# The kv products of three units in eight moved from VectorE to ScalarE and GpSimd in an attention kernel

**Trace summary.** How to read it: one execution, slowest core, us unless ns; L and a number is a source line. 1 busy time by engine, 2 the same in 40 slices (tenths; PEclk the granted TensorE clock), 3 DMA queues, 4 the chain that set the end, 5 groups by cost and what they waited for, 6 DMA issues and landing times.

```text
span 3747.6 us, 85456 instructions
## 1 busy us (share of the span) xinstructions
PE 3113.9 (83%) x31299; PEld 2257.7 (60%) x31299; DVE 3356.4 (90%) x8653; ACT 1529.3 (41%) x2103; POOL 1958.3 (52%) x1776
## 2 busy tenths in 40 slices
PE   5888878888888575888888888888888888888888
PEld 2333333333333364777777777777777777777777
DVE  5999999999999658999999999999999999999996
ACT  3333333333323123444444444444444444444443
POOL 3666666666666302555455555554555545555554
PEclk8999999999999867999999999999999999999999
DMA  3111111111110110000000000000000000000000
GB/s 103 29 43 36 31 45 42 36 31 36 39 43 26 55 48 18 13 17 11 17 15 13 17 11 17 17 11 17 11 17 17 11 17 14 14 17 11 17 15 10
DMA packets 87813, 94.28 MB, mean 25 GB/s; under 512 B 13376, under 2 KB 80864, under 8 KB 87104
## 3 DMA queue, kind: packets, MB, share of 16 engines
q1 hardware_dynamic: 87744, 93.39, 8.3%
HBM read 55.60 MB, written 25.17 MB: 22 GB/s over the span
## 4 chain that ended last, share of the span: by engine, by line
DVE 33%; PE 15%; issue 8%; DVEq 6%; ACT 0%; POOL 0%; DMA 0%; POOLq 0%
DVE i L1564 6%; DVE uh L1624 4%; DVE vl L1629 4%; DVE stage L1637 4%; DVE vl L1627 4%; DVE s L1555 3%; DVEq L1628 3%; DVE vl L1630 3%; PE ps_s L1472 3%; DVE ecode L1594 2%; PE ps_h L1493 2%; PE ps_h L1494 2%; PE ps_h L1495 2%; PE ps_o L1519 2%; DVEq L1595 2%
## 5 line engine op out<-in xcount | busy, mean ns | idle before, releaser
L1380 POOL TENSOR_TENSOR gp<-stage,gp 128x512 f16<-128x512 f32 x512 | 893.0, 1744 | 956.3 <-ACT gp L1431 956.3
L336 POOL TENSOR_TENSOR prod<-state,q_s 128x512 f32<-128x512 f32 x512 | 659.9, 1290 | 446.6 <-DVE state L631 439.0
L1493 PE MATMUL ps_h<-ext,down_t 128*128 128x128 f16 x4096 | 783.9, 231 | 3.5 <-ACT stage L1422 2.2
L1494 PE MATMUL ps_h<-ext,down_t 128*128 128x128 f16 x4096 | 783.6, 231 | 0.0
L1495 PE MATMUL ps_h<-ext,down_t 128*128 128x128 f16 x4096 | 783.4, 231 | 0.0
L1431 ACT ACTIVATE gp<-stage 128x512 f16<-128x512 f32 x512 | 322.0, 629 | 1052.4 <-DVE stage L1637 1052.4
L631 DVE TENSOR_TENSOR_SCAN state<-fb,carry,kv 128x512 f32<-128x512 f32 x512 | 650.7, 1273 | 19.6 <-POOL prod L336 19.6
L795 PE MATMUL o_ps<-prod,red 128*128 128x512 f32 x1024 | 567.5, 637 | 104.5 <-DVE og L568 102.4
L1519 PE MATMUL ps_o<-up_s,gp 128*128 128x256 f16 x2048 | 576.3, 281 | 45.0 <-DVE ey L1644 41.6
L1520 PE MATMUL ps_o<-up_s,gp 128*128 128x256 f16 x2048 | 575.0, 281 | 0.0
L1521 PE MATMUL ps_o<-up_s,gp 128*128 128x256 f16 x2048 | 571.4, 279 | 0.0
(11 more groups left out here) (221 smaller groups left out, 5212.7 us busy)
## 6 DMA issues: line engine op xcount, KB each, us to landing
v_s<-v_p SPq DMA_DIRECT2D x192, 64.0 KB, 2.0
x_in<-in_L_attn_x SPq DMA_DIRECT2D x16, 512.0 KB, 3.9
x_res<-in_L_attn_x SPq DMA_DIRECT2D x16, 512.0 KB, 3.8
x2t_dram<-x2t SPq DMA_DIRECT2D x16, 512.0 KB, 3.0
x_dram<-x SPq DMA_DIRECT2D x16, 512.0 KB, 4.0
exs<-x2t_dram SPq DMA_DIRECT2D x64, 128.0 KB, 2.1
ext<-x2t_dram SPq DMA_DIRECT2D x64, 128.0 KB, 2.0
ex<-x_dram SPq DMA_DIRECT2D x64, 128.0 KB, 2.2
```

Source lines behind the costliest of these rows:

```text
L336: nc.gpsimd.tensor_tensor(prod[:, u % NPROD, :], state[:, u % NS, :], q_s[b][:, u // D, :], ALU.mult).then_inc(s_prod, 1)
L1380: nc.gpsimd.tensor_tensor(gp[i][:, 1, :, ts], gh[i][:, j], gp[i][:, 0, :, ts], ALU.subtract).then_inc(s_gl, 1)
L1493: nc.tensor.matmul(out_k, down_t[:, 0, c, l, :], xt[i][:, 0, c, :], start=c == 0, stop=False)
L1494: nc.tensor.matmul(out_k, down_t[:, 0, c, l, :], xt[i][:, 1, c, :], start=False, stop=False)
```

**Timings so far.**

| what | value |
|---|---|
| time, median of 3 (lowest, highest) | 3750.22 us (3749.32, 3751.56) |
| profiled execution: its own time, its span in the profile | 3749.47 us, 3747.6 us |
| busy share of the span: TensorE, VectorE, ScalarE, GpSimd | 83%, 90%, 41%, 52% |
| scans of the attention (L631): count, busy, mean of one | 512, 650.7 us, 1273 ns |
| kv products (L621): count, busy, mean of one | 512, 350.5 us, 687 ns |
| prod products (L336): count, busy, mean of one | 512, 659.9 us, 1290 ns |

**Computes.**

```python
x = x + attn(layernorm(x));  x = x + experts(layernorm(x))

# attn, b = 2, n = 4096, e = 256, H = 16 heads of D = 16
q = silu(x @ Wq); k = silu(x @ Wk); v = x @ Wv        # each (b, n, H, D)
f = sigmoid(x @ Wf1 @ Wf2);  g = sigmoid(x @ Wg1 @ Wg2)
def step(S, qkvf):                                    # S is (b, H, D, D)
    S = f[..., :, None] * S + k[..., :, None] * v[..., None, :]
    return S, einsum('bhk,bhkv->bhv', q, S)           # q scaled by D ** -0.5
og = scan(step, 0, tokens) * g
out = (og * rsqrt(mean(og * og, -1) + 1e-5) * norm_weight) @ Wo
```

**Patch.** In units with u % 8 in (3, 5, 7), 12 of the 32 of a tile, ScalarE copies the spread value from PSUM to a buffer v_e in SBUF (`lift`), and GpSimd multiplies it by k into kv_p (`away_kv`), right behind the prod of three units earlier. VectorE's scan then reads kv_p, and VectorE makes kv only for the other 20 units. Both new buffers hold two units. Spread u + 2 waits for the copy where unit u is one of the 12. ScalarE's program, which was a plain sequence of pieces, now goes by unit number, with the copies at their units. The experts and the folding are unchanged.

```diff
@@ -46,6 +46,9 @@
 NS = 8
 NPROD = 8
 LAG = 6
+AWAY = (3, 5, 7)
+NS_AWAY = UNITS // 8 * len(AWAY)
+NS_HERE = UNITS - NS_AWAY
...
+        v_e = sb("v_e", [P, 2, TILE])
+        kv_p = sb("kv_p", [P, 2, TILE])
...
+        def away(u):
+
+            return u % 8 in AWAY
+
+        def aways(n, u):
+
+            return n * NS_AWAY + sum(away(v) for v in range(u))
+
+        def heres(n, u):
+
+            return n * NS_HERE + sum(not away(v) for v in range(u))
...
+            def away_kv(n, b, u):
+
+                a = sum(away(v) for v in range(u))
+                pool.wait_ge(s_ve, aways(n, u) + 1)
+                if a >= 2 or not none_before(n):
+                    m, v = (n, [w for w in range(u) if away(w)][-2]) if a >= 2 else (
+                        n - 1, [w for w in range(UNITS) if away(w)][a - 2])
+                    pool.wait_ge(s_scan, m * UNITS + v + 1)
+                nc.gpsimd.tensor_tensor(kv_p[:, a % 2, :], v_e[:, a % 2, :], k_s[b][:, u // D, :], ALU.mult).then_inc(s_kvp, 1)
...
             def heavy(n, b, tail, head):
                 for u in range(UNITS):
 
@@ -337,6 +366,10 @@
                                             ALU.mult).then_inc(s_prod, 1)
                     if head and u == 0:
                         head_rstd(n + 1)
+                    if u == 0:
+                        pool.wait_ge(s_ppfree, n * PP_STEPS + 9)
+                    if u + 3 < UNITS and away(u + 3):
+                        away_kv(n, b, u + 3)
                     if head and u in (13, 14):
                         rest(n + 1, u - 13)
                     if head and u in (18, 19):
@@ -384,21 +417,21 @@
...
-            def gates(n, b):
-                for g in range(EG):
-                    evac(n, b, 9 + g, f_s[b][:, g, :], ACT.Sigmoid)
-                for g in range(EG):
-                    evac(n, b, 11 + g, g_s[b][:, g, :], ACT.Sigmoid)
+            def gates(n, b, k):
+                evac(n, b, 9 + k, (f_s if k < EG else g_s)[b][:, k % EG, :], ACT.Sigmoid)
+
+            def lift(n, u):
+
+                act.wait_ge(s_vb, n * UNITS + u + 1)
+                a = sum(away(v) for v in range(u))
+                if a >= 2 or not none_before(n):
+                    act.wait_ge(s_kvp, aways(n, u) - 1)
+                nc.scalar.activation(v_e[:, a % 2, :], vb[u % 2][:], ACT.Copy).then_inc(s_ve, 1)
...
             def during(n, b, tail, head):
 
+                for u in range(UNITS):
+                    if away(u):
+                        lift(n, u)
+                    if head and u == 0:
+                        head_norm(n + 1)
+                    if head and u in (4, 5):
+                        turned(n + 1, 1 - b, u - 4)
+                    if tail and u == 6:
+                        tail_sq(n - 1, 1)
+                    if tail and u == 8:
+                        tail_rms(n - 1)
+                    if head and u in (9, 11):
+                        values(n + 1, 1 - b, (u - 9) // 2)
+                    if head and u == 16:
+                        second_part(n + 1)
+                    if u == 17:
+                        forget(n, b, 1)
+                        if head:
+                            narrow(n + 1, 1 - b)
+                    if head and u in (19, 21):
+                        query(n + 1, 1 - b, (u - 19) // 2)
+                    if u == 22:
+                        tail_sq(n, 0)
+                    if head and u in (23, 27):
+                        keys(n + 1, 1 - b, (u - 23) // 4)
+                    if tail and u == 24:
+                        tail_norm(n - 1)
+                    if tail and u in (26, 27):
+                        tail_x2t(n - 1, u - 26)
+                    if head and u >= 28:
+                        gates(n + 1, 1 - b, u - 28)
                 if head:
-                    head_norm(n + 1)
-                if tail:
-                    tail_sq(n - 1, 1)
-                if head:
-                    turned(n + 1, 1 - b)
-                if tail:
-                    tail_rms(n - 1)
-                if head:
-                    values(n + 1, 1 - b)
-                    second_part(n + 1)
-                forget(n, b, 1)
-                if head:
-                    query(n + 1, 1 - b, 0)
-                    query(n + 1, 1 - b, 1)
-                if tail:
-                    tail_norm(n - 1)
-                tail_sq(n, 0)
-                if head:
-                    keys(n + 1, 1 - b, 0)
-                if tail:
-                    tail_x2t(n - 1)
-                if head:
-                    keys(n + 1, 1 - b, 1)
-                    gates(n + 1, 1 - b)
                     forget(n + 1, 1 - b, 0)
...
+            def products(n, u):
+
+                a = sum(away(v) for v in range(u)) % 2
+                if away(u):
+                    dve.wait_ge(s_kvp, aways(n, u) + 1)
+                    return kv_p[:, a, :]
+                dve.wait_ge(s_kv, heres(n, u) + 1)
+                return kv[:, u % 2, :]
+
             def scan(n, b, u):
-                dve.wait_ge(s_kv, n * UNITS + u + 1)
+                made = products(n, u)
                 if u % D == 0:
                     dve.wait_ge(s_fb, n * EG + u // D + 1)
                 if u >= NS or not none_before(n):
 
                     dve.wait_ge(s_prod, n * UNITS + u - NS + 1)
                     dve.wait_ge(s_carry, n * CARRIES + (u - NS) // 4 + 1)
-                nc.vector.tensor_tensor_scan(state[:, u % NS, :], fb[:], kv[:, u % 2, :],
+                nc.vector.tensor_tensor_scan(state[:, u % NS, :], fb[:], made,
                                              carry[b][:, u:u + 1], ALU.mult, ALU.add).then_inc(s_scan, 1)
...
@@ -641,7 +700,7 @@
                 dve.wait_ge(s_ppfree, n * PP_STEPS + 11)
                 kv_mult(n, b, 0)
                 for u in range(UNITS):
-                    if u + 1 < UNITS:
+                    if u + 1 < UNITS and not away(u + 1):
                         kv_mult(n, b, u + 1)
                     scan(n, b, u)
...
             def spread(n, b, u):
 
+                m, v = (n, u - 2) if u >= 2 else (n - 1, u - 2 + UNITS)
                 if u >= 2 or not none_before(n):
-                    pe.wait_ge(s_kv, n * UNITS + u - 1)
+                    if away(v):
+                        pe.wait_ge(s_ve, aways(m, v) + 1)
+                    else:
+                        pe.wait_ge(s_kv, heres(m, v) + 1)
                 nc.tensor.matmul(vb[u % 2][:], sel[:, u % 4, :], v_s[b][:, u % D // 4, u // D, :], start=True,
                                  stop=True).then_inc(s_vb, 1)
```

More of the change, by code:

```diff
@@ L166, in attention @@
         s_kv = sem("s_kv")
+        s_ve = sem("s_ve")
+        s_kvp = sem("s_kvp")
         s_scan = sem("s_scan")
@@ L385, in tail_norm, with turned, values, narrow @@
                 i.then_inc(s_x2, 1)
[L387 to L393, removed]
+            def turned(n, b, c):
+                evac(n, b, c, xt[:, 0, c, :], ACT.Copy, XSCALE)
+            def values(n, b, g):
+                if g == 0 and not none_before(n):
                     act.wait_ge(s_vsplit, n)
                     act.wait_ge(s_vs, n * STACKED)
-                for g in range(EG):
[L398 to L401, removed]
+                act.wait_ge(s_ppfull, n * PP_STEPS + 3 + g)
+                bank = pp[(b * PP_STEPS + 2 + g) % 2]
+                nc.scalar.activation(v_f[:, g, :], bank[:], ACT.Copy, scale=w_scl[:, 4:5])
+                nc.scalar.activation(v_p[:, 0, g, :], bank[:], ACT.Copy, scale=w_scl[:, 4:5]).then_inc(s_ppfree, 1)
+            def narrow(n, b):
                 evac(n, b, 4, low[:], ACT.Copy, w_scl[0:48, 5:6])
@@ L438, in tail_rms, with tail_x2t @@
                 nc.scalar.activation(sq[:], sq[:], ACT.Exp, scale=-0.5).then_inc(s_rms, 1)
-            def tail_x2t(n):
-                if not none_before(n):
+            def tail_x2t(n, c):
+                if c == 0 and not none_before(n):
                     act.wait_ge(s_x2st, n * 16)
[L443 to L447, removed]
@@ L449, in during @@
-            def during(n, b, tail, head):
-                if head:
-                    head_norm(n + 1)
-                if tail:
-                    tail_sq(n - 1, 1)
-                if head:
-                    turned(n + 1, 1 - b)
-                if tail:
-                    tail_rms(n - 1)
-                if head:
-                    values(n + 1, 1 - b)
-                    second_part(n + 1)
-                forget(n, b, 1)
-                if head:
-                    query(n + 1, 1 - b, 0)
-                    query(n + 1, 1 - b, 1)
-                if tail:
-                    tail_norm(n - 1)
-                tail_sq(n, 0)
-                if head:
-                    keys(n + 1, 1 - b, 0)
-                if tail:
-                    tail_x2t(n - 1)
-                if head:
-                    keys(n + 1, 1 - b, 1)
-                    gates(n + 1, 1 - b)
+                act.wait_ge(s_x2tp, n * EG + c + 1)
```

(21 more changed lines are left out.)

**Outcome.** The edit cost 1.6% of the run time.

The changed kernel takes 3809.76 us (median; 3807.09 to 3814.58) against 3750.89 us of the kernel before (median of four): ratio 1.0158, 95% interval 1.0141 to 1.0176. It is slower by 59 us. The span of the profiled execution is 3807.7 us. All of it arises in the attention, whose last scan starts at 1,328.1 us of the span, 63.9 us later than before (1,264.2); what follows that scan is 3.8 us shorter than it was.

A forecast was written before the change was run, and what follows sets the result against it. VectorE was taken to bound the attention; losing 8.2 us of products gave a best case of 68.5 us per tile, plus 2 to 3 us of waits: 71 us, saving 16 x 5.7 = 91 us. Forecast 3,659 us, 8 in 10 between 3,618 and 3,712.

The forecast's parts named there:

- TensorE keeps 62 us: Attention tile: TensorE's busy time stays at 62 us, one of three engines ending at 62 to 65 us.
- VectorE's limit: Attention tile: VectorE bounds it, busy 72.4 us before; TensorE's gate waits, 6.8 us per tile, were taken as harmless below that.
- Scan 3 comes about 2.5 us late: Start of each tile: GpSimd waits for unit 3's copy behind ScalarE's four xn operations, delaying scan 3 about 2.5 us.
- its lead: Middle of the tile: GpSimd has only three units of lead, and its extra subtractions eat them; no separate size.
- the best case of 68.5: Attention tile: 68.5 us if VectorE's idle time stays as it was, 3,619 us for the launch.
- The sentence on the other side: Attention tile: in-order waits round four engines, or longer scans, make 78 us or more, 3,771 us; chance of slower 0.05.
- Its other half, longer scans: Attention scans: GpSimd's extra traffic lengthens them, the alternative route to 78 us or more per tile.

**Why the prediction was wrong.**

The forecast was 3,659 us, faster by 91 us; measured were 3,809.8 us, slower by 59 us. The main cause of the loss is TensorE's wait for VectorE's gate product (the product that empties o_ps, the sums of a head group). GpSimd now asks for the spread values three units ahead, and TensorE, which works in order, can't give them while it stands in front of the first sum of a head group. With the two gate products moved one and two units up, the changed kernel took 3,728.8 us, 81 us less; in a kernel with no unit moved the same edit gave 24 us. The difference, 57 us, is about the whole loss: with early gates both kernels stand at a ratio of 0.9937 to the kernel before. It is not the whole miss of 151 us. The second cause is that VectorE's small carry copies (the last column of four states, kept for the next tile) are held while GpSimd works: with zero fills in their place, and the gates left late, the changed kernel took 3,765.4 us, 44 less, of which up to 22 might be gained without the move too.

Point by point:

- *VectorE bounds a tile of 76.8 us, busy 72.4.* Right: 76.8 and 71.9 us over seven tiles.
- *Twelve kv products leave VectorE, 8.2 us of a tile; it is then busy 64.2 us.* The products did go (8.2 us). The busy time became 66.9, because the eight carry copies of a tile grew from 234 to 650 ns, 3.3 us in sum. The trace of before held the sign and it was not read: 49 of 56 copies took about 145 ns, and seven, each begun while a GpSimd instruction ran, 859 to 864. The change gave GpSimd 14 us more of a tile to run. The forecast had no term for this. The Trainium skill, "SBUF — State Buffer", section "Who interferes with whom", says that VectorE's copies and tensor_scalar operations can run in modes that take the port pair shared with GpSimd, which one instruction holds alone, and that an instruction with at most one SBUF input outside those modes does not contend. The traces agree for both: the copies are held (42 of the 56 in the changed kernel, at 592 to 1,150 ns), and the scan, which reads one 128x512 operand from SBUF and one from PSUM, stayed at 1,269 to 1,274 ns.
- *TensorE keeps 62 us.* Its busy time rose from 64.1 to 68.5 us of a tile with the same matmuls, at a granted clock of 0.88 instead of 0.92. Behind the 4.8 us idle at the gate a sum took 2.07 us at a granted clock of 0.50 (1.2 GHz) instead of 1.02 us at 1.00 (2.4 GHz). With the gates early it was busy 63.9 us at 0.94, but with zero fills and late gates 64.3 at 0.93 too, so the clock does not follow from the gates alone. How much of the 81 us is the clock and how much the wait itself, no run separates.
- *TensorE's waits at the gate, 6.8 us per tile, were harmless below VectorE's limit and would at most make 69 us with its busy time.* This is the step that failed. It took a wait as a term of TensorE's own sum. The wait hardly changed its length, 7.5 us of a tile against 6.3, but it stands in front of the next spreads in TensorE's order, and GpSimd's queue stood behind those: GpSimd waited 15.3 us per tile for copies, its prod and normalisation operations came late, and VectorE's wait for spreads rose from 1.7 to 8.3 us. ScalarE's squares wait for the same gate product, 7.2 us of a tile, and the early gates freed them too; in the places looked at ScalarE was free 2.6 us or more before the spread had come, so TensorE's wait ended last. Nor was it harmless before, since moving the gates in a kernel without the move gained 24 us.
- *Scan 3 comes about 2.5 us late, since GpSimd waits for the copy behind ScalarE's four xn operations.* Right: 2.1 to 2.3 us in each of the seven tiles.
- *GpSimd's subtractions in the middle of the tile eat its lead.* Right in kind, but they acted on another path: ScalarE waits for them ahead of the forget factor, and scan 16 came 3.9 us late, where it had been 1.3 before. Put ahead of them, the forget factor was in time, and the kernel took 3,802.3 us, 7 less. One copy in each tile was then held 5.1 us, through a row of GpSimd instructions without a gap, and the copies took 4.5 us per tile more.
- *Two to three us on the best case of 68.5, 71 us per tile.* VectorE's idle time was 16.0 us, not the 7 or so that this came to. The sentence on the other side had the mechanism, in-order waits that pass round four engines at 78 us a tile or more, at 0.05; 82.9 us were measured. Its other half, longer scans, did not come.
- *ScalarE stays below half busy.* Right (32.2 of 82.9 us; a copy took 0.59 us instead of the assumed 0.69), and its new order by unit cost nothing: with no unit moved the kernel took 3,747.2 us, a ratio of 0.9996.

What stays open: with the gates early, the forget factor first and the copies replaced, a tile still took 73.5 us and the kernel 3,682.1 us. Some of the rest is a held tensor_scalar of 2.2 us and the 4.8 us that TensorE's transposes wait behind it; whether the 12 moved products could ever give their 8.2 us per tile was not shown.

**What to carry to other kernels.**

When work moves to an engine that asks for its input earlier, look up every wait of the in-order engine that produces the input, and ask who stands behind it: late gates that cost 24 us while VectorE alone needed the next value, one unit ahead, cost 81 us when GpSimd needed it three ahead (no run varied the lead). Price a move by the idle time of the whole ring, not by the busy time that it takes off the bound engine, above all where it brings three engines within a few us of each other. And look at the spread of durations of small VectorE copies and tensor_scalar operations, not only at their mean, before giving GpSimd more work.

**What the runs showed of the hardware.**

A VectorE copy or tensor_scalar of 128x4 float32 in SBUF, 0.14 or 0.17 us when GpSimd is idle, is held when it comes while a GpSimd instruction is in flight. As a rule it is held for that instruction alone: in seven tiles of the changed kernel 42 of 56 copies began so, took 0.59 to 1.15 us and ended 24 to 31 ns after it, though GpSimd's next instruction followed without a gap. The Trainium skill, "SBUF — State Buffer", section "SBUF: two separate sides", has the pair held for the whole of one instruction, and these copies agree. Others were held longer. With the forget factor copied first, one copy in each tile took 5.1 us and ended only after a row of five GpSimd instructions; in the run with all three edits the tensor_scalar took 2.2 us in each tile, through two instructions. What decides between the two, no run shows. A zero fill of the same four columns took 62 ns, 42 times of 56 beside a running GpSimd instruction, and the batch-norm statistics (402 and 418 ns against 406 and 419 before the change) and the scans (1,269 to 1,276 ns) were not held. GpSimd's own product grew from 1.26 to 1.56 us where VectorE's product of two SBUF operands had started first (VectorE's at 630.21 us, GpSimd's at 630.44 us of the changed kernel's trace).
